# Language-model tower on one core: a new bank order for the first maxima of each pass, mixing products in halves, one turn of maxima and two scores a block later, weights loaded first

## The chip, the cores and the metric

One core of one Trainium2 chip runs the whole kernel; seven cores do nothing. The metric is the device time of one execution in microseconds (us), shorter is better.

## What is computed

Four sequences of 512 tokens go through one layer. Token part (`e` is the one-hot matrix of the tokens, 512 x 256):

```
pos = tril(v[clip(i - j, 0)])            # Toeplitz, 512 x 512
mix = pos @ e ; K = mix @ Wk.T ; Q = e @ Wq.T
h = where(causal, Q @ K.T, 0) @ (e @ Wv.T) + 0.001
```

Then 16 heads of 16 channels of full softmax attention over a layer norm of h, with a residual, and a feed-forward of width 1024 with exact gelu over a second layer norm, whose two weight matrices have a small added part made from 16 tokens of the sequence itself, and a residual.

```
q, k, v = split(ln(h) @ qkv_w.T + qkv_b)
h = h + softmax(q @ k.T / 4) @ v @ out_w.T + out_b
h = h + ffn(ln(h))
```

## The kernel before, in words

Each engine has its own instruction list, written out by hand, and semaphores tie them together: TensorE (PE), ScalarE (ACT), VectorE (DVE), GpSimd (POOL), and SyncE (SP), which issues every DMA in the order of its list. A prologue loads and splits the weights (an fp32 number as a high and a low fp32r part, three passes for a product), does the token part and the projections of sequence 0, the token products of sequence 1, and the first maxima of sequence 0. Then come four passes, one per sequence: three turns of a hardware loop and a last pass without a next sequence (`sequence(b, more)`).

**Attention of a pass.** The heads go in four groups of four. A softmax needs the row maxima ahead of the exponentials, so every head is multiplied out twice. `scores_for_max` (line 1033) makes one tile of 128 queries x 512 keys; 16 of them are a group and 64 a pass, n = 0 to 63. VectorE reduces each to a column of maxima (`max_of`, line 686). When the 16 of a group are there, `turn_max` transposes them on TensorE (line 1040), `max_high` on ScalarE and `max_low` on VectorE write the negated maxima as two rows, and SP copies these by DMA into the stacked query operand (`stack_max`, line 287), under semaphore `max_in[g]`. Then `scoresT_block` (line 1108) makes the transposed scores with the maxima already subtracted, ScalarE takes the exponential (line 503), and `weigh_values` (line 1119) multiplies by the values.

The pass runs over 16 steps s (group g = s // 4, kb = s % 4) of four blocks i each. A text below writes T(s, i) for a block and "score n" for a tile of `scores_for_max`; "maximum n" is its reduction. Behind each block `more_scores` issues one score or two of a later group: scores 21 to 63 are spread over steps 0 to 9. Scores 0 to 20 (`LEAD` = 21) are made before the pass, those of sequence 0 in the prologue, the others in the feed-forward of the sequence before. `weigh_values(s - 1)` stands at the end of step s. `between` puts `turn_max(g + 1)` behind block 1 of the third step of a group (steps 2, 6, 10), and token products of the next sequence into steps 10 to 13.

**What sets the order.** PSUM has eight banks of 128 x 512. `max_bank` names the bank of a score: three rotate from score 21 on (3, 4, 5), two (4, 5) for scores 12 to 19, bank 5 for score 20. Score n waits for `reduced` to reach n - buffers + 1, that is until an earlier maximum has left its bank. In the first pass bank 3 still holds the last projection (`QK` = 3, 4, 2, 3), so behind T(0, 0) TensorE waits for `mix_l` and for `qk_l` = 4, the low parts of both last projections, which VectorE makes behind maximum 20 (line 670). T(0, 2) writes bank 2, which the third projection holds.

SP's list matters in three places. At the start: token ids (two DMAs), Wq, Wk, the position vector, Wv, the other weights. In a pass: `stack_max(1)`, then `wait("scoresT", 16)`, then the six DMAs of group 3's stacked operands (`k_rows(3)`, `q_rows(3)`), which take the place of group 0's; score 48 is the first of group 3 and waits for them (`stack_in[3]`). Then `stack_max(2)` and `stack_max(3)`. Step 6 is named `STACK` in the code: its first block has no score behind it.

**The prologue's maxima.** 16 scores of sequence 0 on three banks, and between them on TensorE: token-value products after scores 2 and 4, a whole `mix_product` (eight matmuls, line 939, four with the high and four with the low part of the Toeplitz matrix) after scores 7 and 10, and a filler matmul (`keep_busy`, line 1046) after each of the others. `turn_max(0)` follows, then scores 16 to 20 with fillers.

## Time and profile before

| | |
|---|---|
| three runs | 501.26, 502.16, 509.98 us (median 502.16) |
| profiled execution | 501.12 us, of which the span from first to last instruction is 499.4 us |
| mean granted TensorE clock | 0.988 |
| busy | TensorE 94%, VectorE 67%, ScalarE 55%, GpSimd 13% of the span |

The profile is one execution. Times in its rows are us from the start of the span. A row of the timeline gives start, duration, engine, line, what is written and read, the count of merged instructions, and in brackets how long the engine had been idle before and what ended it. Matmuls overlap: a row's duration is longer than the distance to the next. The chain of waits is the path of work that ended last, each piece with start and length.

### The profile page before, as it was taken

Reading aid. Unit: us, or ns where it says so; the run is one execution under the profiler, and the core shown is the slowest. Engines: PE = TensorE matmul, PEld = TensorE weight load, DVE = VectorE, ACT = ScalarE, POOL = GpSimd, SP = SyncE. Lnnn points to the kernel's source line nnn. Section 1 sums busy time; section 2 is a strip of 40 time slices with the busy share of each in tenths; the row PEclk is TensorE's granted clock in tenths of the full one; section 3 lists DMA queues with packets and bytes.
Section 4 is the critical chain, followed back from the end, with each engine's and each line's share of the span. In section 5 each row is a group of like instructions: output and inputs, shape, how many; then the busy total and the mean of one; then the engine's idle time right before and its main releaser. Section 6 shows DMA issues by size and latency. Waiting matters only on the chain.

```text
span 499.4 us, 8201 instructions
## 1 busy us (share of the span) xinstructions
PE 470.5 (94%) x2664; PEld 329.5 (66%) x2664; DVE 333.4 (67%) x714; ACT 276.2 (55%) x493; POOL 63.0 (13%) x88
## 2 busy tenths in 40 slices
PE   4989699999999999999999999999999999997994
PEld 2977455575778855575778855575778855435784
DVE  3685878745877888745877888744877887714524
ACT  6664247675354377675354377675354377783440
POOL 4128000000300320000300320000300320001200
PEclk9999969999999999999999999999999999999999
DMA  7527114000350234000350234000350234000001
GB/s 222 190 41 87 43 22 66 3 2 22 71 57 1 42 66 64 1 1 21 71 55 0 41 66 64 1 1 21 71 55 0 41 67 65 3 1 2 0 1 42
DMA packets 14836, 21.12 MB, mean 42 GB/s; under 512 B 3168, under 2 KB 7136, under 8 KB 14816
## 3 DMA queue, kind: packets, MB, share of 16 engines
q1 hardware_dynamic: 14816, 20.87, 23.3%
q8 instruction: 11, 0.18, 0.2%
q14 instruction: 9, 0.07, 0.1%
HBM read 5.92 MB, written 2.10 MB: 16 GB/s over the span
## 4 chain that ended last, share of the span: by engine, by line
PE 77%; DVE 7%; DMA 5%; issue 3%; ACT 3%; SPq 3%; POOL 1%; DVEq 1%; POOLq 0%
PE bank L1108 11%; PE bank L1119 10%; PE bank L1033 10%; PE bank L1274 10%; PE bank L1285 10%; PE bank L913 7%; DMA q_stack<-qk_l 4%; PE bank L1014 4%; DVE row_max L686 3%; PE bank L939 2%; PE bank L949 2%; PE bank L997 2%; PE bank L931 2%; PE bank L1198 2%; SPq L270 1%
## 5 line engine op out<-in xcount | busy, mean ns | idle before, releaser
L686 DVE TENSOR_REDUCE row_max<-bank 128x1 f32<-128x512 f32 x256 | 164.3, 684 | 52.1 <-PE bank L1033 51.0
L503 ACT ACTIVATE probs<-bank 128x512 f32<-128x512 f32 x256 | 138.4, 604 | 72.5 <-PE bank L1108 71.9
L1033 PE MATMUL bank<-k_stack,q_stack 80*128 80x512 f32 x256 | 105.6, 420 | 3.8 <-DVE qk_l L670 1.7
L1108 PE MATMUL bank<-q_stack,k_stack 98*128 98x512 f32 x256 | 101.8, 433 | 0.3 <-ACT probs L503 0.2
L1108 PEld LDWEIGHTS bank<-q_stack,k_stack 98*128 98x128 f32 x256 | 46.5, 193 | 58.8 <-ACT probs L503 38.7
L1119 PE MATMUL bank<-probs,v_ext 128*32 128x512 f32 x512 | 69.0, 612 | 0.7 <-ACT probs L503 0.7
L1033 PEld LDWEIGHTS bank<-k_stack,q_stack 80*128 80x128 f32 x256 | 49.8, 195 | 23.8 <-DVE row_max L686 11.5
L1285 PE MATMUL bank<-w_h,hot 128*128 128x272 f32 x256 | 57.1, 289 | 0.0
L361 POOL TENSOR_TENSOR rstd<-var_eps,minus_half 128x2 f32<-128x2 f32 x16 | 11.7, 730 | 259.6 <-DVE var_eps L637 259.6
L1285 PEld LDWEIGHTS bank<-w_h,hot 128*128 128x128 f32 x256 | 43.6, 189 | 1.2 <-ACT hot L538 0.8
L1285 PE MATMUL bank<-w_l,hot 128*128 128x272 f32 x128 | 36.9, 288 | 0.0
L544 ACT ACTIVATE probs<-bank,b_col 128x512 f32<-128x512 f32 x32 | 21.8, 682 | 25.9 <-PE bank L1280 25.9
L538 ACT ACTIVATE hot<-probs 128x512 fp32r<-128x512 f32 x32 | 20.3, 635 | 21.3 <-PE bank L1285 20.8
L857 DVE TENSOR_TENSOR hot<-probs,hot 128x512 fp32r<-128x512 f32 x32 | 21.9, 684 | 12.6 <-PE bank L1285 11.5
L446 ACT ACTIVATE qk_h<-bank,qk_bias 128x512 fp32r<-128x512 f32 x16 | 10.9, 690 | 27.6 <-PE bank L1014 27.6
L1285 PEld LDWEIGHTS bank<-w_l,hot 128*128 128x128 f32 x128 | 24.2, 189 | 2.2
L395 POOL TENSOR_TENSOR h<-h,b_row 128x256 f32<-128x256 f32 x16 | 11.9, 765 | 103.2 <-PE bank L1285 90.0
L1274 PE MATMUL bank<-xT_h,w_h 128*128 128x512 f32 x64 | 21.9, 418 | 2.6 <-ACT xT_h L441 1.4
L664 DVE TENSOR_TENSOR xT_l<-bank,xT_h 128x512 fp32r<-128x512 f32 x16 | 10.7, 686 | 19.0 <-ACT xT_h L441 19.0
L1119 PEld LDWEIGHTS bank<-probs,v_ext 128*32 128x32 f32 x512 | 10.1, 108 | 18.5 <-ACT probs L503 12.2
L1274 PE MATMUL bank<-xT_h,w_l 128*128 128x512 f32 x64 | 22.1, 396 | 0.0
L1274 PE MATMUL bank<-xT_l,w_h 128*128 128x512 f32 x64 | 19.4, 394 | 0.0
(175 smaller groups left out, 758.5 us busy)
## 6 DMA issues: line engine op xcount, KB each, us to landing
k_stack<-qk_h SPq DMA_DIRECT2D x32, 128.0 KB, 3.9
q_stack<-qk_h SPq DMA_DIRECT2D x32, 128.0 KB, 4.9
k_stack<-qk_l SPq DMA_DIRECT2D x16, 128.0 KB, 4.4
q_stack<-qk_l SPq DMA_DIRECT2D x16, 128.0 KB, 5.3
out_dram<-h SPq DMA_DIRECT2D x16, 128.0 KB, 3.8
probs<-in_idx_dram SPq DMA_DIRECT2D x5, 256.0 KB, 3.3
probs<-in_wqkvT_dram SPq DMA_DIRECT2D x1, 768.0 KB, 6.4
probs<-in_w2T_dram SPq DMA_DIRECT2D x1, 768.0 KB, 9.4
```

Of the source, the lines that this page charges most:

```text
L503: act.activation(probs_ring[:, s % PROBS, i, :], bank[scoresT_bank(n)], ACT.Exp, scale=float(HD) ** -0.5).then_inc(S["exped"], 1)
L538: act.activation(hidT[0][:, k % RING_H, :], gelu[:, k % GELUS, :], ACT.Copy).then_inc(S["hid_h"], 1)
L544: act.activation(gelu[:, k % GELUS, :], bank[UP[k % 3]], ACT.Gelu, bias=b1_col[:, k:k + 1])\
L686: dve.reduce_max(row_max[:, g % 2, at:at + 1], bank[max_bank(n, first)], axis=AX.X)\
L857: dve.tensor_tensor(hidT[1][:, k % RING_L, :], gelu[:, k % GELUS, :], f32(hidT[0][:, k % RING_H, :]), ALU.subtract).then_inc(S["hid_l"], 1)
L913: last = pe.matmul(out, lhs(a, k), rhs(c, k), start=(n == 0), stop=(n == len(passes) - 1))
L1014: last = pe.matmul(bank[QK[n]], wqkvT[a][:, k, P * f:P * (f + 1)], tokT[c][:, k, :], start=(k == 0 and a == 0 and c == 0), stop=(k == ND - ...
L1033: pe.matmul(bank[max_bank(n, first)], q_stack[0:80, g % SLOTS, at + P * i:at + P * (i + 1)], k_stack[0:80, g % SLOTS, at:at + T], start=Tr ...
L1108: pe.matmul(bank[scoresT_bank(n)], k_stack[0:STK, g % SLOTS, T * i + P * kb:T * i + P * (kb + 1)], q_stack[0:STK, g % SLOTS, T * i:T * (i ...
L1119: last = pe.matmul(bank[6][VW * i:VW * (i + 1), :], v_ext[:, kb, GH * g + i, :], probs_ring[:, s % PROBS, i, :], start=(kb == 0), stop=(kb ...
L1274: pe.matmul(bank[UP[k % 3]], w1[a][:, j, P * k:P * (k + 1)], xT[c][:, j, :], start=(n == 0), stop=False)
L1285: last = pe.matmul(bank[SUM[i]][:, 0:WX], hidT[a][:, k % (RING_H, RING_L)[a], P * i:P * (i + 1)], w2[c][:, k, :], start=(k == 0 and n == 0 ...
```

## The change

- `max_bank`: from score 21 on the banks go 4, 5, 3 instead of 3, 4, 5. Scores 21 and 22 count with two buffers, later ones with three. The wait for `qk_l` = 4 moves from behind T(0, 0) to behind T(0, 2), and a wait for `qk_l` = 3 stands ahead of T(0, 2).
- Prologue: a mixing product is issued as two halves of four matmuls, behind scores 7 and 8, and 10 and 11, in the place of the fillers that stood behind 8 and 11. Three fillers are added ahead of `turn_max(0)`.
- `turn_max(1)` and its `max_high` go from behind block 1 to behind block 2 of step 2; `max_low(1)` goes from behind maximum 34 to behind maximum 35. Those of groups 2 and 3 stay behind block 1; `max_low(2)` goes from behind maximum 50 to behind maximum 49.
- Step 6: the four scores stood 0, 1, 1, 2 behind its blocks and stand 0, 0, 2, 2.
- SP issues the DMAs of Wq and Wk ahead of those of the token ids.

```diff
--- before.py
+++ after.py
@@ -180,7 +180,7 @@
                 return 4 + n % 3
             if n < FFN_MAX:
                 return 5 if n < ONE_BANK else 4 + n % 2
-            return 5 if n < LEAD else 3 + n % 3
+            return 5 if n < LEAD else (4, 5, 3)[(n - LEAD) % 3]
 
         def scoresT_bank(n):
 
@@ -228,13 +228,12 @@
 
         @block.sync
         def _(sp):
-            sp.dma_start(idx_row, A["idx"][0].partition_broadcast(P)).then_inc(idx_in, 16)
-            sp.dma_start(idx_col_i[:, :], A["idx_cols"]).then_inc(cols_in, 16)
             sp.dma_start(wstage[:, 3072:3584].rearrange("p (k n) -> p k n", k=ND),
                          A["wq"].rearrange("(k p) n -> p k n", p=P)).then_inc(w_loaded[2], 16)
             sp.dma_start(wstage[:, 3584:4096].rearrange("p (k n) -> p k n", k=ND),
                          A["wk"].rearrange("(k p) n -> p k n", p=P)).then_inc(w_loaded[2], 16)
-
+            sp.dma_start(idx_row, A["idx"][0].partition_broadcast(P)).then_inc(idx_in, 16)
+            sp.dma_start(idx_col_i[:, :], A["idx_cols"]).then_inc(cols_in, 16)
             sp.dma_start(wstage[:, 0:T], bass.AP(A["v_pad"].tensor, 0, [[1, P], [1, T]])).then_inc(w_loaded[0], 16)
             sp.dma_start(wstage[:, T:1024].rearrange("p (k n) -> p k n", k=ND),
                          A["wvT"].rearrange("(k p) n -> p k n", p=P)).then_inc(w_loaded[0], 16)
@@ -502,7 +501,7 @@
                             wait("pv_done", s - PROBS + 1)
                         act.activation(probs_ring[:, s % PROBS, i, :], bank[scoresT_bank(n)], ACT.Exp,
                                        scale=float(HD) ** -0.5).then_inc(S["exped"], 1)
-                        if i == 1 and kb == 2 and g + 1 < NG:
+                        if i == (1 if g else 2) and kb == 2 and g + 1 < NG:
                             max_high(wait, g + 1)
                         if i == 0 and kb == 1 and g >= 1:
                             wait("pv_done", NT * g)
@@ -756,7 +755,7 @@
                 dve.wait_ge(ffn_l, 4)
                 for n in range(LEAD, NG * MG):
                     max_of(wait, n)
-                    if n % MG == 2 and n > 2 * MG:
+                    if n in (2 * MG + 3, 3 * MG + 1):
                         max_low(wait, n // MG - 1)
                     if n == 3 * MG - 1:
                         normalise(0)
@@ -932,14 +931,18 @@
                                      onehotT[:, k, :], start=(k == 0), stop=(k == ND - 1))
                 last.then_inc(S["qg_sum"], 1)
 
+            def mix_part(wait, j, part, banks):
+                for k in range(NT):
+                    last = pe.matmul(bank[banks[j]][:, P * k:T], onehot[:, k, P * j:P * (j + 1)],
+                                     toep[part][:, 0:T - P * k], start=(part == 0 and k == 0),
+                                     stop=(part == 1 and k == NT - 1))
+                if part:
+                    last.then_inc(S["mix_sum"], 1)
+
             def mix_product(wait, j, banks=MIX):
                 wait("hot_made", NT)
                 for part in range(2):
-                    for k in range(NT):
-                        last = pe.matmul(bank[banks[j]][:, P * k:T], onehot[:, k, P * j:P * (j + 1)],
-                                         toep[part][:, 0:T - P * k], start=(part == 0 and k == 0),
-                                         stop=(part == 1 and k == NT - 1))
-                last.then_inc(S["mix_sum"], 1)
+                    mix_part(wait, j, part, banks)
 
             def ev_product(wait, i, banks=EV):
                 if i < ND:
@@ -1023,7 +1026,7 @@
             def scores_for_max(b, ahead, n, first=False):
 
                 g, hd, i = n // MG, n // NT % GH, n % NT
-                buffers = 3 if first and n < MG or n >= LEAD else 1 if n < ONE_BANK or n == FFN_MAX else 2
+                buffers = 3 if first and n < MG or n > LEAD + 1 else 1 if n < ONE_BANK or n == FFN_MAX else 2
                 if n >= buffers:
 
                     seq_waits(pe, b, ahead)("reduced", n - buffers + 1)
@@ -1074,12 +1077,15 @@
                 if n in (2, 4):
                     second("ev_made", n // 2)
                     ev_product(second, n // 2 + 1, EV_FIRST)
-                elif n in (7, 10):
-                    j = (n - 7) // 3
-                    second("ev_made", ND + j + 1)
-                    mix_product(second, j, MIX_FIRST)
+                elif n in (7, 8, 10, 11):
+                    j, part = divmod(n - 7, 3)
+                    if not part:
+                        second("hot_made", NT)
+                        second("ev_made", ND + j + 1)
+                    mix_part(second, j, part, MIX_FIRST)
                 else:
                     keep_busy(7, 1)
+            keep_busy(7, 3)
             turn_max(first, 0)
             scores_for_max(0, 0, MG)
             keep_busy(7, 2)
@@ -1141,7 +1147,7 @@
                 def between(s, i):
 
                     g, kb = s // NT, s % NT
-                    if i == 1 and kb == 2 and g + 1 < NG:
+                    if i == (1 if g else 2) and kb == 2 and g + 1 < NG:
                         turn_max(wait, g + 1)
                     if more and s >= ATT_STEP:
                         if (s, i) == (ATT_STEP, 1):
@@ -1175,14 +1181,19 @@
 
 
                             wait_next("ev_made", i + 1)
+                        if (s, i) == (0, 2):
+                            wait("qk_l", 3)
                         if more and (s, i) == (ATT_STEP + 2, 3):
                             wait_next("att_l", 3)
                         scoresT_block(s, i)
                         if (s, i) == (0, 0):
                             wait_next("mix_l", ND)
+                        if (s, i) == (0, 2):
                             wait("qk_l", 4)
-                        if s < LAST:
-                            more_scores(2 if i == 3 and s in (0, 1, 2, STACK) else 0 if (s, i) == (STACK, 0) else 1)
+                        if s == STACK:
+                            more_scores((0, 0, 2, 2)[i])
+                        else:
+                            more_scores(2 if i == 3 and s < 3 else 1)
                         if s >= LAST and i == 2:
                             weigh_values(s - 1)
                         between(s, i)
```

## Rows read from the trace of the kernel before

**Rows 1.** The page: the granted clock in 40 equal slices, in tenths.

```profile
PEclk9999969999999999999999999999999999999999
```

**Rows 2.** Windows: start:end, length, busy (count) per engine, clock, DMA share, GB/s.

```profile
53.00:60.67 7.67, 4.00 (x13) 1.94 (x14) 6.88 (x12) 0.86 (x2) 0.00 (x0) 0.98 0.15 36
...
60.00:61.00 1.00, 0.33 (x1) 0.33 (x2) 0.54 (x1) 0.00 (x0) 0.00 (x0) 0.66 0.00 0
...
70.00:71.00 1.00, 1.00 (x7) 0.83 (x4) 0.00 (x0) 0.18 (x1) 0.00 (x0) 0.72 0.00 0
```

**Rows 3.** Timeline of TensorE, end of the prologue and first pass.

```profile
53.97 0.28 PE L1040 MATMUL bank<-one_r,row_max 128*16 128x128 f32 x1 [1.06 <-DVE row_max L686]
...
58.56 0.43 PE L1108 MATMUL bank<-q_stack,k_stack 98*128 98x512 f32 x1
60.67 0.79 PE L1033 MATMUL bank<-k_stack,q_stack 80*128 80x512 f32 x1 [1.68 <-DVE qk_l L670]
...
70.08 0.70 PE L1108 MATMUL bank<-q_stack,k_stack 98*128 98x512 f32 x1
```

**Rows 4.** Timeline of VectorE, the prologue's maxima and the first pass.

```profile
48.40 1.89 DVE L686 TENSOR_REDUCE row_max<-bank 128x1 f32<-128x512 f32 x3 [0.38 <-PE bank L1033]
50.84 3.08 DVE L686 TENSOR_REDUCE row_max<-bank 128x1 f32<-128x512 f32 x5 [0.55 <-PE bank L1033]
...
59.14 1.40 DVE L670 SCALAR_TENSOR_TENSOR qk_l<-bank,qk_bias,qk_h 128x512 fp32r<-128x512 f32 x2
61.50 0.69 DVE L686 TENSOR_REDUCE row_max<-bank 128x1 f32<-128x512 f32 x1 [0.96 <-PE bank L1033]
```

**Rows 5.** The chain of waits (start, length, what), prologue and first pass.

```profile
46.86 1.22 PE bank L939 x8
...
63.59 0.85 PE bank L1033 x2
```

**Rows 6.** Timeline of TensorE, second pass, steps 0 to 4.

```profile
176.25 0.40 PE L1108 MATMUL bank<-q_stack,k_stack 98*128 98x512 f32 x1
...
182.68 0.50 PE L1108 MATMUL bank<-q_stack,k_stack 98*128 98x512 f32 x1
...
184.20 0.28 PE L1040 MATMUL bank<-one_r,row_max 128*16 128x128 f32 x1 [0.32 <-DVE row_max L686]
...
189.71 0.50 PE L1108 MATMUL bank<-q_stack,k_stack 98*128 98x512 f32 x1
```

**Rows 7.** Timeline of VectorE, second pass, steps 0 to 2.

```profile
176.92 6.07 DVE L686 TENSOR_REDUCE row_max<-bank 128x1 f32<-128x512 f32 x10 [1.09 <-PE bank L1033]
183.45 1.29 DVE L686 TENSOR_REDUCE row_max<-bank 128x1 f32<-128x512 f32 x2 [0.46 <-PE bank L1033]
...
186.25 0.27 DVE L691 SCALAR_TENSOR_TENSOR neg_max_l<-bank,neg_max_h 16x128 fp32r<-16x128 f32 x1
```

**Rows 8.** SP's issue of a row of maxima, and its way to landing.

```profile
187.22 0.58 SPq L287 DMA_DIRECT2D q_stack<-neg_max_l  x1
...
DMA to landing us min/median/max: 1.8/1.9/1.9
```

**Rows 9.** The chain of waits, second pass, up to score 48.

```profile
191.80 5.26 DMA q_stack<-qk_l
...
197.19 0.47 PE bank L1033
```

**Rows 10.** Start of the kernel: timeline of SP, ScalarE and VectorE.

```profile
1.25 0.42 SPq L232 DMA_DIRECT2D idx_col_i<-in_idx_cols_dram  x1
...
2.09 5.32 ACT L411 ACTIVATE q_stack<-iota_free 96x6144 fp32r<-96x6144 f32 x1
...
13.10 2.15 DVE L588 TENSOR_TENSOR wqkvT_l<-probs,wqkvT_h 128x1536 fp32r<-128x1536 f32 x1 [1.37 <-POOL wqkvT_h L354]
...
16.39 0.69 DVE L610 TENSOR_TENSOR tokT_l<-bank,tokT_h 128x512 fp32r<-128x512 f32 x1 [0.54 <-ACT tokT_h L433]
```

**Rows 11.** Start of the kernel: the chain of waits.

```profile
2.19 4.03 DMA probs<-in_wk_dram
```

## The prediction, made before the changed kernel was run

> **What bounds the kernel now.** I read the page first: TensorE is busy for 94% of the span (the table above), and one of the 40 slices has a granted clock of 6 tenths where the others have 9 or more [rows 1]. So two questions decide: where TensorE waits, and what pulls the clock down. Next the windows by the microsecond. In 60 to 61 us the mean clock is 0.66, so it fell from 1.0 to 0.5 (2.4 to 1.2 GHz) at about 60.3; in 70 to 71 us it is 0.72, so it rose at about 70.6 [rows 2]. These ten microseconds are the first two steps of the first pass. Then the timelines of TensorE and VectorE there. TensorE issues T(0, 0) at 58.56, then waits 1.68 us for VectorE's `qk_l` until 60.67; ahead of it stands an idle time of 1.06 us before the turn of maxima at 53.97 [rows 3]. VectorE makes the last `qk_l` by 60.54 and then waits 0.96 us for score 21 [rows 4]. At the low clock two matmuls of 512 columns take 0.85 us, 0.425 each [rows 5]. Last comes the same stretch of the second pass, where the clock is full: from T(0, 0) at 176.25 to T(2, 0) at 182.68, 6.43 us [rows 6], against 58.56 to 70.08, 11.52 us, in the first [rows 3]. There VectorE sets the pace of the first two steps: ten reductions in 6.07 us, 0.60 us apart [rows 7]. From step 2 on TensorE does, but for two short waits, before the turn of maxima (0.32 us idle [rows 6]) and before score 48, which waits for a DMA [rows 9].
>
> **Part 1, weights first.** The DMA of Wk is issued at 2.19 and takes 4.03 us [rows 11], and the first product waits for it. Two places earlier is the place of the second DMA of the token ids, issued at 1.25 [rows 10], so the product can start 0.9 us earlier; ScalarE is busy until 2.09 + 5.32 = 7.41 with a fill [rows 10], which allows just about that. The token ids land that much later, and VectorE, which took them first, is then free at about 8.0, ahead of what the product gives it. But VectorE is behind a second gate: it works on the low part of `wqkvT` from 13.10 to 15.25, which waits for GpSimd and that for a late DMA that does not move, and only then takes the first low part of the mixing product. The second one, at 16.39 [rows 10], can come straight behind the first, at about 15.8. So 0.6 of the 0.9 us gets through. Bounds: 0 (the ids or another load late) to 0.96 (the gate moves too). **0.6.**
>
> **Part 2, mixing products in halves.** A product holds TensorE for 1.22 us [rows 5], two reductions long. VectorE is idle for 0.38 and 0.55 us behind them [rows 4]; apart from that its 16 reductions run without a hole. With four matmuls (0.6 us) between two scores, score 8 is ready when VectorE comes to it. Behind scores 11 and 12, where halves and scores alternate without a buffer gained, I count 0.1 and 0.2 us of idle left. 0.93 less 0.3 is 0.6 to 0.7. The three added fillers (0.70 us at 0.235 each) fit into the 1.06 us before the turn, which then ends 0.7 earlier on VectorE's last maximum and not on them: cost 0 if so, up to 0.2 if not. Bounds 0.3 to 0.9. **0.7.**
>
> **Part 3, bank order in the first pass.** Score 21 goes to bank 4, which needs only maximum 18, and score 22 to bank 5, behind maximum 20. Both go out, with T(0, 1) and T(0, 2), before the last `qk_l` is there. VectorE then starts maximum 21 right at 60.5 and not at 61.50, and five matmuls stand where TensorE was idle. In the passes behind, all these waits are long over, and the rotation of three banks is the same: 0. What the first pass gains depends on the clock. If it stays full, the stretch runs as in the second pass, where T(2, 0) comes 182.68 - 176.92 = 5.76 us behind the start of maximum 21 [rows 6, 7]: 60.5 + 5.76 = 66.25 against 70.08 [rows 3], 3.8 us. If it falls at 60.3 as before and rises at 70.6, TensorE has four matmuls less to do at 0.425 us, so T(2, 0) comes at about 68.2, but then 2.4 us more of full work runs at half speed: 1.0 us is left. If it falls later, into steps where TensorE is the bound, ten microseconds at half clock cost 5.1, and the part gives 3.8 - 5.1 = -1.3. Bounds -1.3 to 3.8.
>
> What speaks for the full clock: from 53.00 to 60.67 TensorE was busy for 4.00 of 7.67 us [rows 2]; three fillers and five matmuls at 0.235 take 1.9 of the other 3.7, and the clock held over the wait of 1.06 us at 53.97 [rows 3], with a busy stretch ahead of it. I take **3.8**. The Trainium skill (TensorE: Matmul & The Clock Gate, "A second HAM failure mode: psum-queue depth-cycling") says that many micro-idles between groups of matmuls, from cycling through PSUM banks, can make the clock go back and forth. That agrees with the fall at 60.3 behind several idle times, none longer than 1.68 us, and it speaks against this part, since waits on two banks and one remain at scores 18 to 20. By that rule the clock could fall all the same, and the part gives 1.0 or less; it is the first rival.
>
> **Part 4, one turn a block later.** In step 2 TensorE waits for maximum 31 before the turn at 184.20. With T(2, 2) and score 33 ahead of the turn, two matmuls (0.47 us) fill the hole, and the turn still comes at 184.20. All behind it is 0.47 earlier, and T(3, 3) too, which releases SP's six DMAs. What is late next: `max_low(1)` moves behind maximum 35. VectorE goes on without a pause from 183.45 [rows 7], so maximum 35 starts at 183.45 + 4 x 0.60 = 185.87 and `max_low` at 186.47 against 186.25 [rows 7]. SP's second DMA goes at 187.44 for 187.22, and lands 1.9 us later [rows 8], at 189.34. T(4, 0), at 189.71 before [rows 6] and now wanted at 189.24, waits for it until about 189.45. So 0.26 us is left there; queued behind this wait is all of TensorE. SP is free at 188.03 for the six DMAs, which T(3, 3) now releases at 188.1: no loss.
>
> **Part 5, two scores a block later.** The last of the six DMAs is issued at 191.80 and lands 5.26 us later, at 197.06; score 48 is issued at 197.19 [rows 9]. With part 4 it lands at 196.6. T(6, 1) comes 0.26 earlier, at 196.45, then the turn and T(6, 2), so score 48 comes at 197.05 behind TensorE's own work, and T(6, 2), which stood behind it, is done. Score 51 then has to wait for maximum 48 (0.40 us of score, 0.69 of reduction), which takes back 0.2. `weigh_values(5)` starts at about 198.5, 0.45 us earlier than before, both parts together; `max_low(2)`, now behind maximum 49, is not late for step 8. Bounds per pass: -0.2 (DMA of the maxima later than I think) to 0.8 (no wait at T(4, 0), none at score 51). Four passes: **1.8** (-0.8 to 3.2). Everything behind in a pass follows TensorE, so the gain is carried on.
>
> **The sum.** 0.6 + 0.7 + 3.8 + 1.8 = 6.9 us. Against the profiled execution's 501.12 that gives 494.2; the median of the runs lies 1.04 us above it, which would give 495.2. I say **494.7 us**.
>
> **Rival 1: the clock falls all the same,** there or a little later, over the short idle times that remain. For it: it fell behind idle times of this kind. Against: the stretch 53 to 60.7 has half the idle time. Price: part 3 gives 1.0 to -1.3 and not 3.8, so 497.5 to 499.8 on the same base.
>
> **Rival 2: the per-pass moves give nothing,** because T(4, 0) waits for the maxima for as long as part 4 saved, and score 48's DMAs, released by T(3, 3), meet other traffic. For it: the margin at T(4, 0) was 189.71 against 189.1. Against: SP's queue is empty there. Price 1.8: 496.5. That the first part does nothing either, since a late load binds, would make it 497.1.
>
> **Rival 3: slower.** T(4, 0) stops TensorE for its whole list at the start of group 1 in each of four passes. If this wait, with the one at the turn, pulls the clock down there, ten microseconds at half clock follow in a stretch where TensorE is the bound: 5.1 us per pass, 20.5 in all. 494.7 + 20.5 = 515. It decides from two passes on (10.2 against 6.9). Against it: I expect 0.2 us of wait, and 0.3 before the turn never did it.
>
> **Chances.** Forecast 0.63; rival 1 0.20; rival 2 0.12; rival 3 0.03; 0.02 for a gain beyond all bounds, with the clock also better elsewhere. The likeliest case alone spans 493 to 496.5. The range of 8 in 10 takes in most of rivals 1 and 2: 492.8 to 499. Two per cent of 502.16 is 10 us, which is about what a measurement of this kernel can tell from no change: below 492.1 only if the upper bounds of parts 1, 2, 4 and 5 come together, 0.05; above 512.2 rival 3, 0.03; within, 0.92.
>
> **What would show it.** Right: first product near 5.3 us; VectorE's maxima of the prologue with under 0.4 us of idle; a clock of 1.0 through the whole first pass and T(2, 0) some 5 us earlier than 70.08; passes of about 0.45 us less; a wait of 0.2 us at T(4, 0). Wrong: a slice of 6 tenths anywhere in the clock's row, a maximum 48 that starts no earlier within its pass, or an unchanged distance between passes.

## The result, and the profile after

| | before | changed |
|---|---|---|
| median of 5 executions | 502.97 us (501.26 to 509.98) | 499.01 us (498.75 to 499.74) |
| ratio, 95% interval | | 0.9937 [0.9916, 0.9958] |
| profiled execution, span | 501.12 us, 499.4 us | 498.91 us, 497.2 us |
| mean granted clock of that execution | 0.988 | 0.990 |

The change gains 0.6% here, some 3 us by the ratio and 2.2 us between the two profiled executions; in a later series, ten executions of it against 22 of before, the ratio is 0.9915 [0.9876, 0.9953] (e15 below). I had forecast 494.7 us (a gain of 6.4 us on the profiled execution) and a range of 492.8 to 499.0. The sign was right, the size about half of what I said or less, and the median lies just outside the range, in the span of my first rival (497.5 to 499.8, "the clock falls all the same").

Part of the gain shows only in many executions. Executions more than 1.5% above the fastest of their kernel are left out of the comparisons; of the other 82 of the kernel before in the later series, 27 had a mean granted clock of 0.964 to 0.974 (505.5 to 508.7 us), where the best had 0.988 (501.2 to 503.2 us). None of the changed kernel's fifteen was below 0.982, and none took longer than 500.5 us.

The page of the changed kernel: totals of each engine, and the granted clock in 40 slices.

```profile
PE 473.2 (95%) x2665; PEld 330.6 (66%) x2665; DVE 333.0 (67%) x714; ACT 274.6 (55%) x493; POOL 62.7 (13%) x88
...
PEclk9999979999999999999999999999999999999998
```

The sixth slice has 7 tenths where before had 6 [rows 1]. So the clock fell again, in the same place. The windows of the changed kernel say when (start:end, length, busy and count per engine, clock, DMA share, GB/s).

```profile
59.87:69.22 9.35, 8.94 (x28) 4.18 (x27) 8.14 (x13) 4.67 (x8) 0.00 (x0) 0.71 0.36 59
...
63.00:64.00 1.00, 0.91 (x4) 0.61 (x4) 1.00 (x3) 0.41 (x2) 0.00 (x0) 0.89 0.93 191
...
70.00:71.00 1.00, 1.00 (x5) 0.79 (x4) 0.52 (x1) 0.75 (x2) 0.00 (x0) 0.70 0.00 0
```

63 to 64 us has a mean of 0.89, so the clock went to its lower level (1.2 GHz) at about 63.8; 70 to 71 has 0.70, so it was back at 2.4 GHz at about 70.6. It was low for 6.8 us in all. TensorE was busy for 8.94 of the 9.35 us from T(0, 0) to T(2, 0): the engine did not idle, it was slow. Before, the low time was from 60.3 for 10.2 us [rows 2].

TensorE of the changed kernel, first pass: T(0, 0), score 21, T(0, 2), T(2, 0).

```profile
55.28 0.28 PE L1043 MATMUL bank<-one_r,row_max 128*16 128x128 f32 x1 [0.24 <-DVE row_max L685]
...
59.87 0.44 PE L1114 MATMUL bank<-q_stack,k_stack 98*128 98x512 f32 x1
60.14 0.40 PE L1036 MATMUL bank<-k_stack,q_stack 80*128 80x512 f32 x1
...
61.24 0.49 PE L1114 MATMUL bank<-q_stack,k_stack 98*128 98x512 f32 x1 [0.16 <-DVE qk_l L669]
...
69.22 0.80 PE L1114 MATMUL bank<-q_stack,k_stack 98*128 98x512 f32 x1
```

Score 21 goes out right behind T(0, 0), the idle time of 1.68 us [rows 3] is twice 0.16 (ahead of T(0, 2) and of the score behind it), and T(2, 0) comes 9.35 us behind T(0, 0), not 11.52. But T(0, 0) itself is 1.31 us later than before (58.56 [rows 3]). The cause lies at the start. Changed kernel, timeline of TensorE and VectorE:

```profile
4.58 3.78 PE L921 MATMUL bank<-probs 128*128 128x256 f32 x8 [4.58 <-DMA probs<-in_wk_dram]
...
7.12 0.18 DVE L575 CAST idx_col<-idx_col_i 128x20 f32<-128x20 int32 x1 [7.12 <-DMA idx_col_i<-in_idx_cols_dram]
...
11.12 1.06 PE L930 MATMUL bank<-hot,g_mat_l 128*128 128x512 f32 x2
...
17.34 0.46 PE L952 MATMUL bank<-wvT_h,hot 128*128 128x256 f32 x2
```

The same two places before:

```profile
4.73 0.18 DVE L576 CAST idx_col<-idx_col_i 128x20 f32<-128x20 int32 x1 [4.73 <-DMA idx_col_i<-in_idx_cols_dram]
...
11.15 0.63 PE L931 MATMUL bank<-hot,g_mat_l 128*128 128x512 f32 x2
...
15.56 0.45 PE L949 MATMUL bank<-wvT_h,hot 128*128 128x256 f32 x2
```

The first product starts at 4.58 against 6.26 before, but the second only 0.48 earlier, and its matmuls take 1.06 us for two where they took 0.63: half speed. TensorE's clock reached its full level at 9.2 us before and at 16.0 us now. The token-value products (17.34 against 15.56) start 1.78 us later.

VectorE of the changed kernel, the prologue's maxima:

```profile
45.06 7.50 DVE L685 TENSOR_REDUCE row_max<-bank 128x1 f32<-128x512 f32 x12 [6.20 <-PE bank L1036]
52.74 2.48 DVE L685 TENSOR_REDUCE row_max<-bank 128x1 f32<-128x512 f32 x4 [0.17 <-PE bank L1036]
```

One idle time of 0.17 us is left of the 0.38 and 0.55 [rows 4]. And TensorE in the passes behind: `weigh_values(0)`, the turn of maxima and `weigh_values(5)` of the second pass, changed kernel, then before.

```profile
180.70 1.07 PE L1125 MATMUL bank<-probs,v_ext 128*32 128x512 f32 x8
...
183.22 0.28 PE L1043 MATMUL bank<-one_r,row_max 128*16 128x128 f32 x1
...
197.50 1.07 PE L1125 MATMUL bank<-probs,v_ext 128*32 128x512 f32 x8
```

```profile
181.69 1.06 PE L1119 MATMUL bank<-probs,v_ext 128*32 128x512 f32 x8
...
198.88 1.06 PE L1119 MATMUL bank<-probs,v_ext 128*32 128x512 f32 x8
```

16.80 us against 17.19, and no idle time before the turn. I use these six places as marks. Between them the two profiled executions differ so:

| stretch (us) | before | changed | difference |
|---|---|---|---|
| start to token-value products | 15.56 | 17.34 | +1.78 |
| from there to T(0, 0) | 43.00 | 42.53 | -0.47 |
| T(0, 0) to `weigh_values(0)` | 9.66 | 7.48 | -2.18 |
| `weigh_values` 0 to 5, first pass | 18.26 | 18.15 | -0.11 |
| the same, passes 2, 3, 4 | 17.19, 17.21, 17.14 | 16.80, 16.82, 16.78 | -0.39, -0.39, -0.36 |
| sum | | | -2.12 (spans: -2.2) |

Three of the four terms of my sum show in the rows: the halves, the bank order, and the two moves inside a pass. What is missing is at the start and in the clock, and these two I tested.

### The profile page after: what moved, and what is told of

Read it like the earlier page. It is cut to its first block, busy times and chain, and to the rows that moved or that the text cites. A ratio compares the mean times of both kernels' runs of the same rounds, so it can differ in the third digit from the quotient of the medians.

```text
span 497.2 us, 8210 instructions
## 1 busy us (share of the span) xinstructions
PE 473.2 (95%) x2665; PEld 330.6 (66%) x2665; DVE 333.0 (67%) x714; ACT 274.6 (55%) x493; POOL 62.7 (13%) x88
## 4 chain that ended last, share of the span: by engine, by line
PE 83%; DVE 7%; issue 3%; ACT 3%; POOL 1%; DMA 1%; DVEq 1%; SPq 0%; POOLq 0%
PE bank L1114 13%; PE bank L1125 13%; PE bank L1036 11%; PE bank L1285 10%; PE bank L1296 10%; PE bank L912 7%; PE bank L1017 4%; DVE row_max L685 3%; PE bank L936 3%; PE bank L930 2%; PE bank L952 2%; PE bank L1000 2%; PE bank L1209 2%; PE bank L1138 1%; PE bank L1291 1%
## 5 line engine op out<-in xcount | busy, mean ns | idle before, releaser
L1114 PE MATMUL bank<-q_stack,k_stack 98*128 98x512 f32 x256 | 100.7, 431 | 0.5 <-ACT probs L502 0.2
```

The lines of the kernel that those rows point to most:

```text
L1114: pe.matmul(bank[scoresT_bank(n)], k_stack[0:STK, g % SLOTS, T * i + P * kb:T * i + P * (kb + 1)], q_stack[0:STK, g % SLOTS, T * i:T * (i ...
```

## The experiments

Since executions of one kernel differ so much in their mean granted clock, medians over few of them move by a microsecond or two. The marks of one profiled execution are sharper, and I lean on them; but they are one execution each, and what depends on the clock differs from one to the next. "Start" below is the start of the token-value products.

**e1: the changed kernel with the ids' DMAs first again.**

```diff
+            sp.dma_start(idx_row, ...)
+            sp.dma_start(idx_col_i[:, :], ...)
             sp.dma_start(wstage[:, 3072:3584]..., A["wq"]...)
             sp.dma_start(wstage[:, 3584:4096]..., A["wk"]...)
-            sp.dma_start(idx_row, ...)
-            sp.dma_start(idx_col_i[:, :], ...)
```

> The changed kernel with the DMAs of the token ids ahead of Wq and Wk again (part 1 undone). Theory A, the order of the loads costs time: the ids' columns landed at 7.12 us instead of about 4.7, the position vector and Wv by 10.2 instead of 8.6, and T(0, 0) came 1.9 us later than it should. Undone, T(0, 0) comes at 57.9 to 58.0 (59.87 in the changed kernel) and the time is 1.5 to 2.5 us below the changed kernel, near 497. Rival B, the start is slow only because TensorE's clock was low until 16.0 in that execution, by chance: then the time stays within 0.5 us of the changed kernel on the median, and T(0, 0) varies between executions with either order.

Measured: 498.41 us (498.12 to 498.57), ratio 0.9875 [0.9806, 0.9944]; start at 17.39, T(0, 0) at 61.33 (1.5 us of that from a spell of low clock at 32 us, see e8). The order of the DMAs alone is not what made the start late: with the ids first again it was just as late, and its second product ran at half speed too:

```profile
11.89 1.06 PE L931 MATMUL bank<-hot,g_mat_l 128*128 128x512 f32 x2
...
17.39 0.46 PE L953 MATMUL bank<-wvT_h,hot 128*128 128x256 f32 x2
```

The full clock came at 15.2 us here. My theory that the late ids are the cause fell. T(0, 0) to T(2, 0) took 7.65 us, at full clock: the 7.69 of the forecast (66.25 less 58.56).

**e2: before, with the weights first and nothing else.** The diff of e1, turned round, on the kernel before.

> The kernel before with only Wq and Wk first (part 1 alone). Theory A: T(0, 0) at 60.4 instead of 58.56, time 1.5 to 2.5 us above before. Rival B: T(0, 0) between 57.9 and 58.6 when the clock rises as early as before, time the same or 0.6 lower. In both I look at when the ids land, and when the matmuls of line 930 run at half speed.

Measured: 502.71 us (501.92 to 508.39), ratio 0.9978 [0.9936, 1.002]. Its profiled execution, the slowest of the ten at a mean clock of 0.971, started the first product at 4.48, reached the full clock at 16.6 and the start at 17.85. The part gives nothing that can be measured.

**e3: before, with the bank order and its waits and nothing else.**

```diff
-            return 5 if n < LEAD else 3 + n % 3
+            return 5 if n < LEAD else (4, 5, 3)[(n - LEAD) % 3]
...
-                buffers = 3 if first and n < MG or n >= LEAD else ...
+                buffers = 3 if first and n < MG or n > LEAD + 1 else ...
...
+                        if (s, i) == (0, 2):
+                            wait("qk_l", 3)
                         scoresT_block(s, i)
                         if (s, i) == (0, 0):
                             wait_next("mix_l", ND)
+                        if (s, i) == (0, 2):
                             wait("qk_l", 4)
```

> The kernel before with only the bank order and its two waits (part 3 alone). Theory C: the idle time ahead of T(0, 0) (1.06 and 0.47, 0.56 us) still pulls the clock down within the first two steps, so the part gives 1 to 2.5 us instead of 3.8; T(2, 0) at 67.5 to 69. Rival D: in the changed kernel it was the later start that moved the stretch into a bad place; here the clock stays full and T(2, 0) comes at 66.3, 3.8 us off.

Measured: 499.36 us (497.47 to 502.5), ratio 0.9894 [0.9806, 0.9983]; mean clocks 0.998, 0.995, 0.990 and 0.977, from the fastest to the slowest. This part alone can't be told from the whole change; four executions and an interval this wide say no more. The profiled execution had the clock low from 62.3 to 69.2, and T(0, 0) to `weigh_values(0)` took 7.82 us:

```profile
60.20 0.44 PE L1108 MATMUL bank<-q_stack,k_stack 98*128 98x512 f32 x1
...
68.02 1.60 PE L1119 MATMUL bank<-probs,v_ext 128*32 128x512 f32 x8
```

**e4: before, with parts 4 and 5 together.** The hunks of `between`, `max_high`, `max_low` and step 6 alone.

> The kernel before with only the turn of maxima a block later and the two scores a block later (parts 4 and 5). From the changed kernel's second to fourth pass, 0.36 to 0.41 us per pass between the first weigh_values and the one of step 6: 1.5 us in all. Rival: the 0.45 predicted, 1.8 us, with part of it lost in the changed kernel to other parts. Either way the first low-clock stretch of 10.2 us stays.

Measured: 500.9 us (499.33 to 504.69), ratio 0.993 [0.9885, 0.9975]; `weigh_values` 0 to 5 takes 16.81, 16.79 and 16.77 us in passes 2 to 4, some 0.4 us less per pass. The first pass had its spell of low clock, here 13.7 us.

**e5: before, with the halves and the three fillers alone.**

```diff
-                elif n in (7, 10):
...
-                    mix_product(second, j, MIX_FIRST)
+                elif n in (7, 8, 10, 11):
...
+                    mix_part(second, j, part, MIX_FIRST)
...
+            keep_busy(7, 3)
             turn_max(first, 0)
```

> The kernel before with only the mixing products in halves and the three fillers (part 2 alone). Local effect: from the first score to the first turn of maxima 11.25 us in the kernel before, 10.73 in the changed one; here 10.7. Theory C (the idle time ahead of T(0, 0) pulls the clock down, and it needs fillers and bank order together to hold it): the clock still falls in the first two steps, because the wait of 1.7 us for the last low part is still there, and the time is 0.5 to 1 us below before at the same granted clock. Rival E, the fillers alone hold the clock: mean clock above 0.99 and 4 us or more below before.

Measured: 502.97 us (500.65 to 506.35), ratio 0.997 [0.9925, 1.0015]. The medians can't tell it. The marks can: from the prologue's first score to the turn of maxima 10.65 us (46.08 to 56.73), against 11.25 in the kernel before (42.72 to 53.97).

**e6 and e7: part 4 alone, part 5 alone,** each with its `max_low` where it must stand, on the kernel before.

```diff
 e6
-                        if i == 1 and kb == 2 and g + 1 < NG:
+                        if i == (1 if g else 2) and kb == 2 and g + 1 < NG:
 e7
-                            more_scores(2 if i == 3 and s in (0, 1, 2, STACK) else 0 if (s, i) == (STACK, 0) else 1)
+                            more_scores((0, 0, 2, 2)[i] if s == STACK else 2 if i == 3 and s < 3 else 1)
```

> The kernel before with only the turn of group 1 a block later (part 4 alone). Distance from weigh_values(0) to weigh_values(5) in the passes behind the first: 17.19, 17.21, 17.14 us before, 16.80 in the changed kernel. Theory F, the two parts are one gain, since an earlier T(3, 3) also brings score 48's DMAs forward: 16.75 to 16.85 here. Theory G, each takes its own hole: 16.95 to 17.05 here.

> The kernel before with only the scores of step 6 a block later (part 5 alone). Theory F: the wait for the DMA goes, and the wait of score 51 for maximum 48 takes it back, so the same distance is 17.05 to 17.15 (17.20 before). Theory G: 16.9 to 17.0.

Second pass of e6, `weigh_values(0)`, turn, `weigh_values(5)`, and behind it the same of e7:

```profile
186.44 1.06 PE L1119 MATMUL bank<-probs,v_ext 128*32 128x512 f32 x8
...
188.95 0.28 PE L1040 MATMUL bank<-one_r,row_max 128*16 128x128 f32 x1
...
203.26 1.06 PE L1119 MATMUL bank<-probs,v_ext 128*32 128x512 f32 x8
```

```profile
185.61 1.07 PE L1119 MATMUL bank<-probs,v_ext 128*32 128x512 f32 x8
...
188.13 0.28 PE L1040 MATMUL bank<-one_r,row_max 128*16 128x128 f32 x1 [0.31 <-DVE row_max L686]
...
202.86 1.06 PE L1119 MATMUL bank<-probs,v_ext 128*32 128x512 f32 x8
```

e6: 16.82 us, as with both. e7: 17.25, as before, with the idle time of 0.31 us still ahead of its turn. Part 4 gives the whole 0.4 us, part 5 nothing. (Single executions: 504.62 and 505.0 us, both with a low clock in the first pass, 20.5 us of it in e6 and 13.7 in e7, and for 3.4 us at 31 to 33.)

**e16: the changed kernel without part 5.** Step 6 has its scores at 0, 1, 1, 2 and `max_low(2)` its old place.

> The changed kernel with the four scores of step 6 where they were (part 5 undone). From e6 and e7: distance weigh_values(0) to weigh_values(5) 16.8 us as in the changed kernel, the same time within 0.3 us. Rival: with part 4 in place part 5 keeps score 48's DMA off the path, and without it the distance is 17.0.

Measured: 498.91 us (497.83 to 500.46), ratio 0.9892 [0.9822, 0.9961]; passes of 16.80, 16.80 and 16.76 us. The same from the other side: part 5 is free, and worth nothing. (In the profiled execution the clock was low from 63.5 for 10.2 us.)

**e8: e1 with more fillers ahead of the first pass,** to see whether the clock then holds.

```diff
             for n in range(MG + 1, LEAD):
                 scores_for_max(0, 0, n)
-                keep_busy(7, 1)
+                keep_busy(7, (2, 1, 3, 1)[n - MG - 1])
```

> The changed kernel with the ids first, as e1, and three more filler matmuls behind scores 17 and 19 of the prologue (0.235 us each, in waits of 0.47 and 0.56 us). Theory C: the clock stays at 1.0 through the first pass in every execution; T(0, 0) to weigh_values(0) 6.65 us, as in e1, and T(0, 0) not later. Since e1 already showed a full clock there, the time is the same as e1's within 0.3 us. Rival: a filler delays a score that VectorE waits for, 0.2 to 0.5 us more than e1.

Measured: 498.09 us (496.78 to 498.8), ratio 0.9878 [0.9791, 0.9965]. The full clock held through the first pass, T(0, 0) to `weigh_values(0)` took 6.66 us. As in e1 (at 32.2) it was low for 3.4 us, at 30.9, in the middle of the prologue. The windows there, and the same two of e14:

```profile
30.00:32.00 2.00, 1.16 (x3) 0.97 (x4) 1.91 (x4) 0.55 (x2) 0.00 (x0) 0.71 0.00 0
32.00:34.00 2.00, 2.00 (x7) 1.52 (x6) 2.00 (x6) 0.13 (x1) 0.00 (x0) 0.50 0.00 0
```

```profile
30.00:32.00 2.00, 1.78 (x10) 1.31 (x10) 0.94 (x3) 1.08 (x2) 0.00 (x0) 1.00 0.00 0
32.00:34.00 2.00, 1.95 (x9) 1.42 (x8) 2.00 (x5) 0.00 (x1) 0.00 (x0) 1.00 0.00 0
```

**e14: e8 with four fillers there as well.**

```diff
             turn_tok(first)
+            keep_busy(2, 4)
             first("tokT_l", 1)
```

> e8 with only the four fillers behind the first transposes. Theory: the low stretch of 3.4 us at 31 goes; from the first projection matmul to the first score 12.3 us as in before, not 13.8 as in e8; 1.4 to 1.5 us below e8, 496.5. Rival: the stretch only moves a few us, the time is e8's.

**e15: the changed kernel once more, in the same series.**

> The changed kernel itself. 498.7 to 499.8 as before if its spread is its own; if the clock in the first two steps is left to chance, one execution in three or four lies at 496 to 497.5 (clock full in the first pass) or above 501.

Measured: e14 496.78 us (495.23 to 499.45, 4 executions), ratio 0.9858 [0.9786, 0.993]; e15 499.09 us (495.92 to 500.47, 10), ratio 0.9915 [0.9876, 0.9953]. e14's profiled execution had no low time between the start and the last 8 us, and from the projections to the prologue's first score it took 12.31 us where e8 took 13.84: the spell at 31 us costs 1.5. That the four fillers are what removed it isn't shown: e9 below has none there and had no spell either. e14 has the lowest median of all, 2.3 us below the changed kernel's, but from four executions (one of them 499.45 us at 0.989), and the two intervals overlap: that it is better is likely and not certain.

e15's profiled execution, at 495.92 us, is the forecast's case: no fall of the clock in the first pass. Its windows there, and TensorE's T(0, 0) and `weigh_values(0)`:

```profile
60.00:66.00 6.00, 5.48 (x20) 2.47 (x23) 6.00 (x11) 4.31 (x8) 0.00 (x0) 1.00 0.53 87
66.00:72.00 6.00, 6.00 (x33) 3.15 (x26) 5.27 (x10) 3.22 (x8) 0.00 (x0) 1.00 0.01 1
```

```profile
59.18 0.44 PE L1114 MATMUL bank<-q_stack,k_stack 98*128 98x512 f32 x1
...
65.82 1.06 PE L1125 MATMUL bank<-probs,v_ext 128*32 128x512 f32 x8
...
66.81 0.50 PE L1114 MATMUL bank<-q_stack,k_stack 98*128 98x512 f32 x1
```

7.63 us from T(0, 0) to T(2, 0). So the same kernel on the same data has the spell in one execution and not in another. It costs: 9.35 less 7.63 is 1.72 us up to T(2, 0), and 0.48 behind it up to `weigh_values(5)` (16.28 against 15.80), 2.2 of the 3.0 us between the two executions. Of e15's ten only this one was at 0.998; nine were at 0.982 to 0.990 and took 498.2 to 500.5 us, so the one in three or four that I expected was one in ten.

**e12: the changed kernel without its three fillers ahead of the turn.**

> The changed kernel without the three fillers ahead of the turn of maxima. Theory C: these 0.7 us of work belong to what holds the clock, so low stretches in the first pass become longer or more frequent than in the changed kernel: some executions at a mean clock of 0.98 or below and 501 or more. Rival: the bank order alone decides, and the times are those of the changed kernel, 498.7 to 499.8.

Measured: 497.77 us (495.58 to 503.25), ratio 0.9894 [0.9851, 0.9936]. The idle time before the turn is 0.94 us, not 0.24, and the stretch to it as good as the same (10.65 us against 10.73): the fillers cost under 0.1 us. The median is 1.3 us below e15's, with intervals that overlap. Whether they do anything for the clock these ten executions don't tell: one at 0.998, two at 0.975, below all of the changed kernel's.

**e9, e11, e13 and e10: an early clock.** e9 is e8 with 15 matmuls on constants ahead of the first product and 6 ahead of the second, so that TensorE is at work from the start. e13 adds e14's fillers. e10 is e13 with VectorE's "gate" of the prediction taken away: the low part of `wqkvT` goes behind the mixing low parts, that of `woT` and the selections (small copies) behind the values. e11 is e10 with the weights' DMAs first.

```diff
 e9
+            pe.wait_ge(consts, 8)
+            warm_up(15)
             pe.wait_ge(w_loaded[2], 32)
...
+            warm_up(6)
             pe.wait_ge(split_l, ND)
 e10
-            for n in range(3):
+            for n in range(2):
                 weight_low(n)
...
-            weight_low(3)
-            selections()
+            weight_low(2)
...
+            weight_low(3)
+            selections()
```

> e8 with 15 filler matmuls on TensorE before Wk lands and 6 between the first product and the next. Theory H, the start depends on when TensorE's clock rises (9.2 to 15.2 us in the executions so far, the token-value products at 15.56 to 17.4): with work from 2.8 us on the clock rises before 8 us, the eight matmuls of the first product stand 0.21 us apart for part or all instead of 0.43, and the token-value products start at 15.2 to 15.8; 0.5 to 2 us below e8. Rival: VectorE's and the loads' chain bounds the start, so it is the same as e8 when e8's clock rose early (16.0).

> e9 and four fillers behind the first transposes. Theory: with work ahead of Wk's landing and in the idle time of 0.98 us behind the transposes nothing of the clock is lost up to the end of the first pass. Mean clock 0.995 in nearly all executions (the rest is the low stretch at the very end), median 495.5 to 496.5, below before and after. Rival: e9's slower executions (0.988, 499.2 to 499.8) were caused elsewhere, and the spread stays.

> e9, and VectorE makes the low part of wqkvT behind the low parts of the first mixing products instead of ahead of them, the one of woT and the selections later still, and four fillers follow the first transposes. Theory H with the gate of the prediction: the low part of the first mixing product no longer waits for the weights' chain, and the attention product starts at 16.2 to 17.0 instead of 17.7 to 18.2. The low-clock stretch of 3.4 us at 31 to 35, seen in six executions, goes. In all 2 to 4 us below e8: 494 to 496. Rival: the gate binds nothing, the gain is the clock's alone.

> e10 with Wq and Wk loaded first (part 1 on a start whose clock no longer depends on it). Theory J, weights first makes the ids and the other loads later and buys nothing, since the next product needs the ids' one-hot matrices too: the second product starts no earlier than in e10, the mixing product 0 to 1.5 us later. Rival K, with the clock held weights first is worth 0.3 to 0.9 us, as I predicted for part 1.

| | median us (n) | full clock from | start | first score to turn |
|---|---|---|---|---|
| before | 502.97 (5) | 9.2 | 15.56 | 11.25 |
| changed | 499.01 (5) | 16.0 | 17.34 | 10.73 |
| e9 | 498.86 (9) | 8.8 | 15.34 | 10.70 |
| e13 | 499.66 (12) | 9.2 | 15.45 | 10.64 |
| e10 | 501.8 (12) | 11.0 | 15.90 | 14.36 |
| e11 | 501.07 (12) | 9.0 | 15.54 | 14.18 |

With the clock full by 9.2 us the start is at 15.3 to 15.7, whatever comes first: e9 (ids first) 15.34, e11 (weights first) 15.54, e16 (weights first) 15.70. Across the profiled executions of all 18 kernels it follows the clock, a few tenths aside, from 15.34 (full at 8.8) to 17.85 (full at 16.6).

The gate binds in one case: the weights are first and the clock is full early enough. From the start to the first product with `tokT_h` it is 2.15 us in before, changed, e9 and e10 alike, but 2.50 us in e12 (clock full from 13.3) and 3.12 us in e16 (from 9.0), with TensorE waiting for VectorE's low part, which waits for the gate:

```profile
17.65 0.50 PE L952 MATMUL bank<-wvT_h,hot 128*128 128x256 f32 x2 [0.79 <-DVE tokT_l L609]
```

```profile
14.84 2.15 DVE L587 TENSOR_TENSOR wqkvT_l<-probs,wqkvT_h 128x1536 fp32r<-128x1536 f32 x1 [1.79 <-POOL wqkvT_h L353]
16.92 1.27 DVE L609 TENSOR_TENSOR tokT_l<-bank,tokT_h 128x512 fp32r<-128x512 f32 x2
```

With the weights first the gate itself is later, 14.84 against 13.10 [rows 10] (14.39 in the changed kernel's profile, 14.41 in e15). With a late clock TensorE is later still and doesn't notice. With an early one the weights-first order cost a microsecond, in the one execution that shows it: e16's prologue reached its first score at 43.84, before's at 42.72. e11 doesn't show this, since its gate is out of the way.

Early matmuls gave no lower median all the same. In all four kernels that have them the row of maxima for T(4, 0) of the first pass took 3.4 to 3.5 us to land, and TensorE waited 1.55 to 1.65 us; in none of the other 14 did TensorE wait for it. e13, the issue's time to landing (first fence) and TensorE's wait and the clock behind it (second):

```profile
DMA to landing us min/median/max: 3.4/3.4/3.4
```

```profile
73.74 0.61 PE L1122 MATMUL bank<-q_stack,k_stack 98*128 98x512 f32 x1 [1.58 <-DMA q_stack<-neg_max_l]
```

```profile
72.00:74.00 2.00, 0.42 (x5) 0.27 (x2) 0.28 (x1) 0.00 (x0) 0.00 (x0) 0.99 0.39 129
74.00:76.00 2.00, 2.00 (x6) 1.50 (x6) 1.02 (x2) 1.19 (x2) 0.00 (x0) 0.50 1.01 153
```

A wait of 1.58 us, and the clock low from 74.0 for 6.8 us. This looks like my third rival, in one pass of one execution; in e9, e10 and e11 the same wait stood there and the clock held behind it. The wait alone costs e9 its gain: `weigh_values` 0 to 5 of the first pass took 18.43 us against 16.79 in e15.

What the slow transfers share is a packet of another queue. In e9, of the DMA queues from 70 to 74 us:

```profile
q8 instruction: 1, 0.02, 1.8%
```

The page calls q8 the instruction queue; its packets have 16 KB. Of the 576 transfers of a row of maxima in the 18 profiled executions 38 took over 2.0 us, and each of the 38 had one in flight beside it; of the other 538 only 13 had. With early matmuls one comes at 71.3 us in e9, while the row is on its way, and at 77.4 in e14, over 3 us after it has landed. No edit moved the packet alone, so that it is the cause is likely and not shown.

e10 and e11 lost 3.5 to 3.7 us in the prologue's maxima. VectorE and GpSimd of e10:

```profile
38.55 2.35 DVE L601 CAST sel_h<-one_r 128x4 fp32r<-128x4 f32 x1
...
40.88 3.48 DVE L601 CAST sel_h<-one_r 128x4 fp32r<-128x4 f32 x1
```

```profile
38.02 2.85 POOL L372 TENSOR_TENSOR w_l<-xn,w_h 128x1024 fp32r<-128x1024 f32 x1
40.84 3.50 POOL L372 TENSOR_TENSOR w_l<-probs,w_h 128x1536 fp32r<-128x1536 f32 x1
```

A copy of 128x4 takes 3.48 us and ends with GpSimd's subtraction. I had moved the copies into its time. They put the first maximum off by 2.3 us; the rest went where TensorE then waited 1.69 us ahead of a score and the clock was low for 3.4 us (from 48.5 in e10, 46.5 in e11).

## Why the prediction was wrong

**Part 3, the step that failed: "if it stays full ... I take 3.8".** The mechanism is as I wrote it. At full clock T(0, 0) to T(2, 0) takes 7.63 to 7.65 us in e1, e8, e14 and e15, and I had worked out 7.69. But I had two cases, 3.8 at full clock and 1.0 if it falls, and put the first into the sum as if it were settled by the idle time that the change removes. Removing it made a fall rarer and shorter, and didn't rule it out. Between 3.4 us ahead of T(0, 0) and T(2, 0) of the first pass the clock fell in all six profiled executions with the old bank order, for 10.2 to 23.9 us, and in five of the twelve with the new one, for 6.8 to 10.2 us. And of the executions that count, 1 of 89 with the new order had a mean clock of 0.975 or below, where before had 27 of 82. The changed kernel met both cases: it fell in the profiled execution and not in e15's. Of its fifteen executions in the two series one had a mean clock of 0.998 (495.92 us), the others 0.982 to 0.993; where in these it was low, no trace shows. In the profiled execution the part gave 2.2 us, between the two, since the clock fell later (63.8) and for 6.8 us, not 10.2. Rival 1, at 0.20, was the case that came, but that the median lies in its span is partly luck: it had 1.0 or less for this part, and the 1.8 us lost at the start, which no rival had, make up for the 2.2. The Trainium skill's rule that I had set against the part (TensorE: Matmul & The Clock Gate, "A second HAM failure mode: psum-queue depth-cycling") names falls among such waits; the trace agrees in that the clock fell among short waits, and does not show that these were the cause, since e15's execution had the same ones (0.24, 0.47, 0.56 and 0.16 us from the turn to T(0, 2) in both).

**Part 1, forecast 0.6, bounds 0 to 0.96.** It was worth nothing that can be measured: e2's ratio of 0.9978 has an interval that holds 1, e1, with the part undone, is no slower, and with an early clock e11 started at 15.54, e9 and e13 (ids first) at 15.34 and 15.45. Two steps of it failed. The first product did start earlier (4.58, more than I thought), but the second waits for the ids' one-hot rows too, and their column landed at 7.1 instead of 4.7. I had written that VectorE "is then free at about 8.0, ahead of what the product gives it"; it was free at 9.4, and I had not asked what else is made from the ids. And the gate waits for a load that I had called one "that does not move": GpSimd's step ahead of it began at 12.88, not 11.31. So where the gate binds (e16), it binds later, by 1.7 us, and the part costs time. What stood outside my bounds altogether was the time at which the clock first becomes full, 9.2 us in before's execution and 16.0 in this one, with 1.8 us on the start. The windows don't show that it was low: their clock reads 1.00 up to its first record, 4 to 16 us included. The second product's rows do (1.06 for 0.63 us).

**Part 2, forecast 0.7.** Right, a little less than forecast: 0.5 between the two profiles and 0.6 in e5, with fillers at less than 0.1 (e12), and 0.17 us of idle time left where I had counted 0.3.

**Parts 4 and 5, forecast 0.45 per pass.** Right in size, 0.40, with the wait at the turn gone. But part 4 makes all of it (e6), and part 5 nothing (e7, e16): I had left 0.26 us of part 4 behind T(4, 0) and taken the rest from step 6. The wait that I expected at T(4, 0), 0.2 us, is 0.07 (from the third to the fourth `weigh_values` of the pass 3.14 us against 3.07), so the 0.47 goes through but for that. At score 48 e6 still had an idle time of 0.15 us (0.18 before, ended by the DMA); part 5 takes it away and gives it back at score 51, as I had written. Rival 2 is out. In the first pass of the changed profile the 0.4 us is paid back to the clock (18.26 to 18.15).

**The sum.** Forecast 6.9 = 0.6 + 0.7 + 3.8 + 1.8. Profile against profile it is -1.8 + 0.5 + 2.2 + 0.1 + 1.1 = 2.1. In e15's execution, with the full clock in the first pass and from 14.0 us at the start, it is -1.2 + 0.6 + 3.0 + 1.5 + 1.2 = 5.1 of 5.2. So of the missing 4.8 us nearly 3 are the clock, in the first pass and at the start; the other 1.8 lie at the start alone, between the 0.6 forecast for part 1 and the 1.2 lost in e15's execution, where the full clock was still late.

**What stays open:** what decides in one execution whether the clock falls at 60 to 64 us. Of the twelve profiled executions with the new bank order it held in five of the six that had e8's added fillers ahead of it, and in two of the six without. But e9, with them, had two of nine executions at 0.988 and e14 one of four at 0.989; this is a hint and no rule.

## What to carry to other kernels

Where the gain of an edit depends on the granted clock, put the chance of each level into the forecast and not the better one as a fact, and look at several executions before you call a low stretch fixed or an engine late: here one kernel ran at 495.9 and at 500.5 us. Before moving a load forward, list every product that its displaced neighbours feed, and every load behind them; a first matmul 1.7 us earlier was worth nothing. And look at several executions of an edit that only adds instructions, too: 21 early matmuls came with a wait of 1.6 us more than 60 us later. Of several moves made together, test each alone: one of five brought the whole gain of its pair.

## What the runs showed of the hardware that I had not expected

- The full clock comes anywhere from 8.8 to 16.6 us after the start, with hardly anything changed: 9.2 in before, 15.2 in e1 and 10.4 in e8, whose instructions up to the prologue's scores are the same. The Trainium skill (TensorE: Matmul & The Clock Gate, "Part 1: The HAM clock gate (the "warmup" mystery)") says that the number of slow matmuls at the start differs from run to run for the same kernel; these traces agree.
- A small copy on VectorE can wait for GpSimd: 128x4 took 0.16 us elsewhere, and 2.35, 3.48 and 1.32 us beside subtractions of 2.85, 3.50 and 1.27 us, ending with them. The Trainium skill (SBUF — State Buffer, "SBUF: two separate sides") says that the two engines share a port pair which one instruction holds exclusively for its whole length; the rows agree.
- A transfer of one row of maxima took 1.8 to 1.9 us in most cases and 3.4 to 3.5 us once in each of e9, e10, e11 and e13. All 38 of 576 that took over 2.0 us had a 16 KB packet of the instruction queue in flight beside them, and 13 of the other 538 had.
- A kernel can have a low clock for 6.8 us in one execution and none there in the next, with the same waits ahead of it (changed: 498.91 and 495.92 us).
